# First steps: low parts of the feed-forward weights on GpSimd, W1 rounded before the first ranks, unread products behind the first score row

**Profile.** How to read it: one execution, slowest core, us unless ns; L and a number is a source line. 1 busy time by engine, 2 the same in 40 slices (tenths; PEclk the granted TensorE clock), 3 DMA queues, 4 the chain that set the end, 5 groups by cost and what they waited for, 6 DMA issues and landing times.

```text
span 1137.3 us, 17896 instructions
## 1 busy us (share of the span) xinstructions
PE 1080.0 (95%) x5456; PEld 713.6 (63%) x5456; DVE 831.6 (73%) x1249; ACT 557.9 (49%) x816; POOL 744.8 (65%) x405
## 2 busy tenths in 40 slices
PE   3889997899999999999999999999999999999997
PEld 3889996555656565656565656565656565566553
DVE  7999987578676867777677767777677768766641
ACT  4745545245454545454545454445444545454553
POOL 3566636367766776677667766776667666867764
PEclk8999998799999999999999999999999999999998
DMA  5533235654454545554455445543654274526400
GB/s 199 186 112 106 99 110 153 145 132 103 93 139 113 117 99 107 144 116 89 101 147 118 97 95 136 121 108 80 149 127 102 66 166 110 122 44 147 99 2 19
DMA packets 86427, 128.37 MB, mean 113 GB/s; under 512 B 27498, under 2 KB 45420, under 8 KB 85872
## 3 DMA queue, kind: packets, MB, share of 16 engines
q1 hardware_dynamic: 86384, 127.85, 46.0%
HBM read 22.43 MB, written 16.78 MB: 34 GB/s over the span
## 4 chain that ended last, share of the span: by engine, by line
PE 76%; DVE 4%; issue 2%; SPq 1%; POOL 1%; DMA 1%; ACT 0%; DVEq 0%; POOLq 0%
PE a_bank_o L1352 20%; PE a_bank_s L1338 12%; PE a_bank_m L1313 10%; PE a_bank_s L1339 10%; PE a_bank_f L92 8%; PE a_bank_f L1276 8%; PE a_bank_d L1363 5%; PE a_bank_f L1264 2%; DVE kept_work L1123 1%; DVE kept_work L1138 1%; DVE a_mx L1146 1%; POOL a_psum L963 0%; DMA a_q<-kept_qs 0%; SPq L100 0%; PE a_bank_m L1286 0%
## 5 line engine op out<-in xcount | busy, mean ns | idle before, releaser
L1146 DVE TENSOR_REDUCE a_mx<-a_bank_m 128x2 f32<-128x1024 f32 x251 | 306.3, 1220 | 219.6 <-PE a_bank_m L1313 219.6
L1068 ACT ACTIVATE a_p<-a_bank_s 128x1024 f32<-128x1024 f32 x256 | 262.5, 1025 | 353.5 <-PE a_bank_s L1339 352.8
L963 POOL TENSOR_TENSOR a_psum<-a_psum,a_p 128x1024 f32<-128x1024 f32 x128 | 308.5, 2410 | 28.3 <-ACT a_p L1068 22.6
L959 POOL TENSOR_TENSOR a_psum<-a_p 128x1024 f32<-128x1024 f32 x64 | 157.1, 2455 | 247.4 <-PE a_bank_d L1363 130.2
L1352 PE MATMUL a_bank_o<-a_p,a_v 128*64 128x512 f32 x1024 | 251.0, 605 | 0.1
L1338 PE MATMUL a_bank_s<-a_q,a_k 68*128 68x512 f32 x512 | 218.6, 427 | 1.0 <-ACT a_p L1068 0.7
L1339 PE MATMUL a_bank_s<-a_q,a_k 128*128 128x512 f32 x512 | 203.6, 398 | 0.0
L1313 PE MATMUL a_bank_m<-a_k,a_q 66*128 66x512 f32 x502 | 164.8, 409 | 17.3 <-DVE a_mx L1146 15.8
L1338 PEld LDWEIGHTS a_bank_s<-a_q,a_k 68*128 68x128 f32 x512 | 97.0, 189 | 132.2 <-issue 83.5
L1352 PEld LDWEIGHTS a_bank_o<-a_p,a_v 128*64 128x64 f32 x1024 | 63.4, 136 | 119.7 <-issue 116.6
L1313 PEld LDWEIGHTS a_bank_m<-a_k,a_q 66*128 66x128 f32 x502 | 90.0, 191 | 49.3 <-DVE a_mx L1146 24.9
(11 more groups left out here) (194 smaller groups left out, 1657.9 us busy)
## 6 DMA issues: line engine op xcount, KB each, us to landing
a_q<-kept_qs SPq DMA_DIRECT2D x128, 256.0 KB, 4.4
kept_work<-kept_qs SPq DMA_DIRECT2D x128, 128.0 KB, 2.3
a_q<-kept_qs SPq DMA_DIRECT2D x128, 128.0 KB, 2.3
a_k<-kept_work SPq DMA_DIRECT2D x96, 128.0 KB, 3.9
kept_xT<-scratch_xt SPq DMA_DIRECT2D x8, 1024.0 KB, 5.2
kept_qs<-in_x SPq DMA_DIRECT2D x8, 512.0 KB, 4.0
scratch_xt<-kept_outs SPq DMA_DIRECT2D x8, 512.0 KB, 4.4
scratch_xt<-xTl SPq DMA_DIRECT2D x8, 512.0 KB, 4.8
```

Of the source, the lines that this page charges most:

```text
L959: pool.tensor_tensor(psum[:], p[:, 0], p[:, 1], ALU.add).then_inc(psum_done, 1)
L963: pool.tensor_tensor(psum[:], psum[:], p[:, kt], ALU.add).then_inc(psum_done, 1)
L1068: act.activation(p[:, kt], bank_s[:], ACT.Exp).then_inc(exp_done, 1)
L1146: dve.tensor_reduce(mx[:, parity, 2 * i:2 * i + 2], bank[:], axis=AX.X, op=ALU.max).then_inc(max_done, 1)
```

**Timings so far.**

| | us |
|---|---|
| median of 3 runs (lowest, highest) | 1141.45 (1138.98, 1149.08) |
| the profiled execution's own time | 1139.13 |
| its span in the profile | 1137.3 |
| TensorE busy in the span | 1080.0 (95%) |
| VectorE busy | 831.6 (73%) |
| GpSimd busy | 744.8 (65%) |
| ScalarE busy | 557.9 (49%) |

**Computes.**

```python
xn = _layernorm(x, axis=-1)
x = x + _L0_attn_ref(xn, Wq, Wk, Wv, Wo) + _L0_ffn_ref(xn, w_router, W1, b1, W2, b2)

# in _L0_ffn_ref, with k = S // 2
scores = jnp.einsum('bsd,d->bs', hidden_states, w_router)
top_scores, top_idx = jax.lax.top_k(scores, k)
weights = jax.nn.sigmoid(top_scores)
selected = jnp.take_along_axis(hidden_states, top_idx[:, :, None], axis=1)
h = jax.nn.gelu(jnp.einsum('bkd,df->bkf', selected, W1) + b1)
processed = jnp.einsum('bkf,fd->bkd', h, W2) + b2
update = weights[:, :, None] * processed          # added back at the picked rows
```

**Modification.**

`weight_lo` moves from VectorE to GpSimd: the low part of W1 comes in step 1 behind the low part of sequence 0, and the low part of W2 behind the residual sum of sequence 0, which itself moves behind the power that gives the reciprocal deviation of sequence 1. ScalarE rounds W1 in step 1 ahead of the ranks of sequence 0 in place of behind them. TensorE gets 24 products whose results nobody reads, behind the first score row: 12 times one on rows 0 to 63 and one on rows 64 to 127 of `pick`, into the two banks of the hidden layer.

```diff
+UNREAD = 12
         # GpSimd
+        def weight_lo(n, lo, hi):
+            pool.wait_ge(w_hi, n + 1)
+            pool.tensor_tensor(flat(lo), stage[:, n], flat(hi).bitcast(F32), ALU.subtract).then_inc(w_lo, 1)
...
         def step(n, f, b, par):
+            first = isinstance(f, int) and f == 0
             if f is not None and b is None:
                 low_part(f, par)
-            if f is not None:
-                if isinstance(f, int) and f == 1:
-                    pool.wait_ge(w_lo, 1)
+            if first:
+                weight_lo(0, W1l, W1h)
+            if f is not None and not first:
                 residual(f, par)
             if n is not None:
...
                 pool.tensor_tensor(rstd[:, 1 - par], vare[:, 1 - par], mhalf[:], ALU.pow).then_inc(rstd_done, 1)
+            if first:
+                residual(f, par)
+                weight_lo(1, W2l, W2h)
         # ScalarE, step, between the rounding of xn and the sums of the ranks
             if f is not None:
+                if isinstance(f, int) and f == 0:
+                    act.wait_ge(w_in[0], 16)
+                    act.activation(flat(W1h), stage[:, 0], ACT.Copy).then_inc(w_hi, 1)
                 act.wait_ge(cmp_done, 2 * TT * (f + 1))
         # ScalarE, weights
             if i == 1:
-                for n, w in enumerate((W1h, W2h)):
-                    act.wait_ge(w_in[n], 16)
-                    act.activation(flat(w), stage[:, n], ACT.Copy).then_inc(w_hi, 1)
+                act.wait_ge(w_in[1], 16)
+                act.activation(flat(W2h), stage[:, 1], ACT.Copy).then_inc(w_hi, 1)
         # VectorE
-        def weight_lo(n, lo, hi):
-            dve.wait_ge(w_hi, n + 1)
-            dve.tensor_tensor(flat(lo), stage[:, n], flat(hi).bitcast(F32), ALU.subtract).then_inc(w_lo, 1)
...
-            if second:
-                weight_lo(0, W1l, W1h)
...
             if i == 1:
-                weight_lo(1, W2l, W2h)
                 dve.wait_ge(bias_hi, 2)
         # TensorE
+            def unread_products():
+
+                pe.wait_ge(mem_set, 5)
+                for i in range(UNREAD):
+                    for j in range(2):
+                        rows = slice(j * HD, (j + 1) * HD)
+                        pe.matmul(bank_h[j][:], pick[rows, :],
+                                  pick[rows].rearrange("p (o c) -> p o c", o=1).to_broadcast([HD, TT, P]),
+                                  start=True, stop=True)
...
                 last.then_inc(srow_mm, 1)
+                if b is None and isinstance(f, int) and f == 0:
+                    unread_products()
```

**Outcome.** Run time stayed within half a per cent, up by 0.42%.

The changed kernel takes 1147.58 us (median of 20 runs, 1143.84 to 1151.18), the kernel before 1141.6 us (20 runs, 1138.86 to 1149.08). The ratio is 1.0042 with a 95% interval of 1.003 to 1.0055: slower by 0.42%, some 4.8 us of 1141.6. Times of one and the same kernel scatter by 7 to 10 us, so the ratio with its interval counts and not the difference of two runs (the two profiled executions differ by 8.7 us).

A forecast was written before the change was run, and what follows sets the result against it. The prediction took VectorE to set the pace in the first 32 us: 4.6 to 6.6 us gained, less 4 to 6 us of stalls, about 1 us earlier. So 1141.45 - 1, about 1140.5 us, range 1134 to 1147 us.

The forecast's parts named there:

- these waits: Second step: VectorE's normalization and scores of sequence 1 each can wait a whole GpSimd instruction, 4 to 6 us in all.
- the third step could gain 4.6 to 6.6 us: VectorE's third step: 4.6 us earlier without both weight subtractions, some 2 us more without the bias row's wait.
- the sum of the waits: Second step on VectorE: 4 to 6 us of stalls, leaving the third step about 1 us earlier than before.
- TensorE's wait for the gl parts: TensorE's hidden layer starts later, but its wait for the gl parts, ready at 41.41 us, hides this.
- The case that came true: W2l jumps in after the first normalization instruction: scores and hidden layer some 7 us late, TensorE cools, about 1146 us.
- The forecast of a gain: Whole kernel: VectorE's third step starting about 1 us earlier makes it 1 us faster, 1141.45 - 1, about 1140.5 us.
- The clock: TensorE: unread products raise the clock earlier and halve the selection's 4 us, but VectorE is the limit there.

**Why the prediction was wrong.**

The prediction was about 1140.5 us, with a range of 1134 to 1147 us; the kernel took 1147.58 us, against 1141.6 us before.

- **The cause of the slowdown** is that GpSimd's subtraction for W2, put right behind the first residual sum, ran from 24.02 to 28.60 us, just when VectorE normalized sequence 1. Both work on SBUF alone there, and the one waited for the other's whole instruction: the normalization took 5.72 us in place of 1.38. With that one instruction moved behind the scores, on the same engine, the normalization took 1.37 us and the kernel came back to 1.0004 of the time before (0.9986 to 1.0022), against 1.0042 (1.003 to 1.0055) with it in the way. The Trainium skill, page "SBUF — State Buffer", section "Who interferes with whom", says that VectorE and GpSimd share a pair of ports, which one holds for a whole instruction while the other blocks, and that only some VectorE instructions use it, those with two inputs in SBUF among them. The trace agrees: two tiny VectorE instructions that met GpSimd's W1l and residual sum ended within 0.05 us of them (19.91 and 19.89 us, 24.09 and 24.05), while the statistics (BATCH_NORM_STATS2 in the rows), whose one input lies in SBUF too, took 1.41 us beside W1l, as before.
- **What was right.** The prediction named these waits, the order of GpSimd's work and its times: W1l to 20.1 us (19.89 measured), the residual sum to 23.8 (24.05), W2l to 28.5 (28.60). It said that the third step could gain 4.6 to 6.6 us, and the work that left VectorE was 6.7 us. That the time would stay within 1% held.
- **The first wrong step** was the sum of the waits: "I expect 4 to 6 us of such stalls, so that VectorE reaches the third step about 1 us earlier". They came to 8.8 us, and the step started 2.14 us later. The normalization and the scores, which the prediction had in mind, waited 5.4 us, as it said; what it put at nothing is the waits of two tiny instructions (8 and 4 columns), 3.4 us together, as long as what was left of a GpSimd instruction. By the same arithmetic the third step would have started 1.3 us earlier without them.
- **The second wrong step** was that TensorE's wait for the gl parts (the low parts of the hidden layer, made on GpSimd) hides the later hidden layer. There were 3.9 us of slack (the first rounded part of the hidden layer was ready at 32.44 us, the gl parts began at 36.31), but that part came 8.15 us later (begun at 39.94 us in place of 31.79). So the gl parts began 4.33 us later, ran into VectorE's `Gm`, the selection's operand for the next sequence (4.53 us in place of 2.33), and the 2.14 us became 4.62 at the fourth step, which is the whole loss: 0.42% of 1141.6 us is 4.8 us.
- **The case that came true** had a price in the prediction: W2l jumps in after the first normalization instruction, scores and hidden layer come some 7 us late, TensorE cools, about 1146 us. Measured: W2l began 0.02 us after the normalization, the score row came 7.50 and the hidden layer 6.80 us late, at half the clock, and 1.0042 times 1141.6 us is 1146.4. The prediction took it for the unlikely side. In all four profiled kernels with this order (also without the unread products, with twice as many, and with the subtractions in pieces) W2l began 0.01 to 0.02 us after the normalization, since the same residual sum had held up the VectorE instruction before it; and in the trace before, a residual sum had already got in between W2l and the bias row, two instructions of VectorE that follow each other.
- **The forecast of a gain** had a weak link besides: that an earlier third step makes the kernel as much faster. With W2l behind the scores the third step started 2.20 us earlier than before the change, the fourth 0.30 us, and the kernel took the same time. That no gain was possible here is not shown: W2l cost VectorE 1.64 us in its new place.
- **The clock.** The prediction said that the unread products raise the clock earlier and halve the selection's 4 us, and that this does not matter. The first half did not last: by 22 us the granted clock was 0.50 again, the selection took 2.07 us for its first half as before (2.08), and the hidden layer began at 0.50. The second half holds: without the unread products the ratio was 1.0039 (1.002 to 1.0059), the same loss.
- **What stays open.** With both subtractions back on VectorE the first 188 us were those of the kernel before, and the ratio was 1.0019 (0.9999 to 1.0038). Whether the unread products and the early rounding cost anything later stays open. The kernel with W2l behind the scores keeps both, and its interval, with the 0.30 us gained by the fourth step, leaves them at most some 0.25%. How much of the 4.6 us the half clock of the hidden layer adds to the late scores is open too.

**What to carry to other kernels.**

Work moved from VectorE to GpSimd can come back as waits of VectorE where both work on SBUF alone at that time; lay the two timelines side by side and put the long GpSimd instruction beside VectorE's reads of PSUM. One long GpSimd instruction cost VectorE here as much as was left of it, however small the instruction that it met, so count the tiny instructions too; cutting it into eight pieces only handed the wait on. Slack in a wait is good for as many microseconds as it is long: count the delay against it before calling it hidden. And an earlier start of one step is a gain only if the next step starts earlier too.

**What the runs showed of the hardware.**

VectorE's instructions that read PSUM went through beside GpSimd unhampered: the comparisons took 0.75 us each beside W1l, as without it, and `GT` 1.40 us beside a residual sum. The statistics (BATCH_NORM_STATS2), which read and write SBUF, did so too: 1.41 us beside W1l, as before the change, and 1.39 us beside W2l where that came later. So it is not every work on SBUF that waits. An instruction of 4 columns waited 2.2 us.

The 24 unread products of 512 columns, on alternating row halves, took 4.12 us together, 0.34 us for a pair. After them TensorE stood still but for four transposes (18.11 to 18.76 us, in 0.65 us, against 1.11 us before at half the clock), and from 22 us on it was at half the clock (0.50). What the first set of products had gained was lost before the selection began.
